# Attention residual rows: gathered from the output in place of an addition on GpSimd

## The edit

GpSimd's addition is gone. `xb` is gathered from the output, where the rows with the bias already stand once all source rows are scattered. The last four of these scatters all move to step 1, and the first gather of output rows waits for all of them. Because a target's edges may run over a tile's border, the gather for tile t waits until the scatter of results of tile t-3 has landed, and the scatter for tile t waits until the gathers up to tile t+2 have landed. One result is scattered per step, five steps behind, at the start of GpSimd's step.

```diff
-SRC_STEPS = 6
+SRC_STEPS = 1
...
             def x_rows(t):
                 wait(eng, cs_hd, t - 3)
-                wait(eng, cg_y, t - 3)
                 gather(xd[t % XR], x, dx_i[:, t:t + 1], N, c_x[t % 2])
...
             def step_c(tau, b):
+                if real(tau - 5):
+                    t = tau - 5
+                    for k in range(max(t, 0), min(t + 3, NT)):
+                        eng.wait_ge(c_xb[k % 2], dma_count(k, k % 2))
+                    wait(eng, cv_y, t + 1)
+                    wait(eng, c_out[t % 2], dma_count(t - 2, t % 2))
+                    scatter(out, drow_i[:, t:t + 1], y[t % YR], N, c_out[t % 2])
                 if real(tau + 2) and tau > 0:
                     x1_rows(tau + 2)
...
-                if real(tau - 1):
-                    t = tau - 1
-                    wait(eng, cv_y, t - 3)
-                    wait(eng, c_xd[1 - b], dma_count(t, 1 - b))
-                    eng.tensor_tensor(xb[t % XR], xd[t % XR], bo_sb[:, :], ALU.add).then_inc(cg_y, 1)
                 if real(tau + 3):
                     x_rows(tau + 3)
                 if 1 <= tau <= SRC_STEPS:
                     for t in range(*src_rows_of(tau)):
                         src_row(t)
-                for t in dst_rows_of(tau):
+                if real(tau - 2):
+                    t = tau - 2
                     if t == 0:
                         eng.wait_ge(cg_src, 16 * NT)
-                    wait(eng, cv_y, t + 1)
-                    wait(eng, c_out[t % 2], dma_count(t - 2, t % 2))
-                    scatter(out, drow_i[:, t:t + 1], y[t % YR], N, c_out[t % 2])
+                    wait(eng, cv_y, t - 3)
+                    wait(eng, c_xb[b], dma_count(t - 2, b))
+                    if t >= 3:
+                        wait(eng, c_out[(t - 3) % 2], dma_count(t - 3, (t - 3) % 2))
+                    gather(xb[t % XR], out, dx_i[:, t:t + 1], N, c_xb[b])
...
                     # VectorE, where y is made
-                    wait(eng, cg_y, t + 1)
+                    wait(eng, c_xb[q], dma_count(t, q))
                     eng.tensor_tensor(y[t % YR], banks[7][:, :], xb[t % XR], ALU.add).then_inc(cv_y, 1)
```

More of the change, by code:

```diff
@@ L361, in gnn_kernel @@
         d_dk, cg_src = sem("d_dk"), sem("cg_src")
-        c_x, c_xd, c_kv, c_out = (sems(n) for n in ("c_x", "c_xd", "c_kv", "c_out"))
+        c_x, c_xd, c_kv, c_out, c_xb = (sems(n) for n in ("c_x", "c_xd", "c_kv", "c_out", "c_xb"))
         (cv_mom, cs_rstd, cs_nb, cs_hd, cp_Td, cs_hTd, cv_hTd,
          cp_q, cv_q, cv_ks, cv_a, cp_aT, cs_aT, cv_fwd, cv_e, cp_E, cs_ex, cv_mask,
-         cs_carry, cv_vw, cp_cum, cv_den, cv_o, cp_oT, cs_oT, cp_y, cv_y, cg_y) = (
+         cs_carry, cv_vw, cp_cum, cv_den, cv_o, cp_oT, cs_oT, cp_y, cv_y) = (
             sem("c_" + n) for n in (
                 "mom rstd nb hd Td hTd_hi hTd_lo q qs ks a aTp aTs fwd e E ex mask "
-                "carry vw cum den o oTp oTs yp yv yg").split())
+                "carry vw cum den o oTp oTs yp yv").split())
         kv = nc.dram_tensor("kv_scratch", (EP, 2 * D), f32).ap()
```

## The program it belongs to

```python
h = relu(layernorm(x))
x = x + attention(h, edge_index)     # x after the first part

# attention(s, (src, tgt)), 8 heads of 64
q  = (s @ Wq.T + bq);  k, v = split(s @ Wkv.T + bkv)
a  = sum(q[tgt] * k[src]) * scale            # per edge and head
ex = exp(a - segment_max(a, tgt)[tgt])
o  = segment_sum(ex / segment_sum(ex, tgt)[tgt] * v[src], tgt)
return o @ Wo.T + bo
```

## The kernel as it stood

| what | value |
|---|---|
| median of 3 runs | 586.09 us |
| profiled execution, its time | 591.87 us |
| its span on the core | 589.9 us |
| busy over the span: PE, DVE, POOL, ACT | 82%, 77%, 58%, 45% |
| 465 to 475 us, attention: PE, DVE, ACT, POOL busy of 10 us | 9.90, 9.48, 5.30, 5.58 us |
| same stretch: granted clock, DMA share, GB/s | 1.00, 0.42, 129 |
| VectorE line 1525 makes the first and the last `y` | 409.7 us, 577.1 us |

### One profiled run, no edit

How to read it: one execution, slowest core, us unless ns; L and a number is a source line. 1 busy time by engine, 2 the same in 40 slices (tenths; PEclk the granted TensorE clock), 3 DMA queues, 4 the chain that set the end, 5 groups by cost and what they waited for, 6 DMA issues and landing times.

```text
span 589.9 us, 8206 instructions
## 1 busy us (share of the span) xinstructions
PE 482.7 (82%) x2265; PEld 271.0 (46%) x2265; DVE 454.1 (77%) x1154; ACT 266.5 (45%) x640; POOL 343.1 (58%) x314
## 2 busy tenths in 40 slices
PE   5769758775897599868888899569999999999971
PEld 2656425554776444424444444234454454454430
DVE  8756779896975557778887877557999999999740
ACT  0635435773555434433344434354654655655210
POOL 1686777777774443424667767545567665666110
PEclk9989959997879579989999999878999999999987
DMA  5899997878874567876777578524335434334000
GB/s 130 307 318 312 334 314 266 290 142 175 217 137 138 178 185 238 240 284 211 254 253 247 182 240 332 170 84 142 96 109 159 130 111 144 115 112 142 31 31 11
DMA packets 43947, 110.76 MB, mean 188 GB/s; under 512 B 10808, under 2 KB 11764, under 8 KB 43370
## 3 DMA queue, kind: packets, MB, share of 16 engines
q1 hardware_dynamic: 26622, 68.60, 35.3%
q0 software_dynamic: 17280, 41.63, 24.7%
HBM read 63.81 MB, written 52.02 MB: 196 GB/s over the span
## 4 chain that ended last, share of the span: by engine, by line
PE 48%; DVE 16%; DMA 15%; issue 8%; ACT 5%; POOL 4%; SPq 3%; DVEq 0%; POOLq 0%; ACTq 0%
PE bank L1014 22%; PE bank L1093 8%; DMA psort_scratch<-Pt,rank_s 4%; PE bank L1108 4%; DMA hs_o<-x_dram 3%; PE bank L1033 3%; DMA out_dram<-hs_o 2%; DVE qk L1497 2%; DMA Pt<-psort_scratch 2%; POOL hs_o L377 2%; PE bank L957 2%; PE bank L1025 2%; PE bank L985 1%; DMA base<-x_dram 1%; DMA XO<-x_dram,xidx 1%
## 5 line engine op out<-in xcount | busy, mean ns | idle before, releaser
L1014 PE MATMUL bank<-WT,hT 128*128 128x512 f16 x480 | 112.5, 385 | 18.8 <-issue 17.4
L1014 PEld LDWEIGHTS bank<-WT,hT 128*128 128x128 f16 x480 | 46.2, 99 | 71.0 <-issue 22.5
L1093 PE MATMUL bank<-WA,hs_o 128*128 128x512 f32 x160 | 75.5, 615 | 2.7 <-ACT hs_o L808 1.2
L1014 PE MATMUL bank<-WT,M 128*128 128x512 f16 x240 | 61.3, 410 | 1.9 <-DVE M L1379 1.5
L517 POOL DMA_INDIRECT XO<-x_dram,sx_i x20 | 22.3, 1113 | 54.6 <-DVE XO L1413 44.9
L1093 PEld LDWEIGHTS bank<-WA,hs_o 128*128 128x128 f32 x160 | 29.4, 194 | 34.1 <-issue 29.6
L517 POOL DMA_INDIRECT WT<-x1c_scratch,td x20 | 20.9, 1047 | 38.1 <-DMA WT<-x_dram,dx_i 32.8
L522 POOL DMA_INDIRECT out_dram<-WA,drow_i x20 | 20.4, 1020 | 33.0 <-DVE WA L1525 28.6
L1014 PEld LDWEIGHTS bank<-WT,M 128*128 128x128 f16 x240 | 25.0, 110 | 30.3 <-issue 8.2
L783 ACT ACTIVATE std<-mv,eps 128x1 f32<-128x1 f32 x20 | 5.9, 294 | 53.1 <-DVE mv L1429 53.1
L985 PE MATMUL bank<-WA,M 128*128 128x128 f32 x120 | 19.6, 304 | 12.5 <-DVE Pt L1297 7.8
(11 more groups left out here) (275 smaller groups left out, 1325.7 us busy)
## 6 DMA issues: line engine op xcount, KB each, us to landing
base<-x_dram SPq DMA_DIRECT2D x26, 512.0 KB, 5.8
out_dram<-base SPq DMA_DIRECT2D x26, 512.0 KB, 3.3
hs_o<-x_dram SPq DMA_DIRECT2D x13, 512.0 KB, 5.7
out_dram<-hs_o SPq DMA_DIRECT2D x13, 512.0 KB, 5.2
Pt<-psort_scratch SPq DMA_DIRECT2D x20, 256.0 KB, 4.7
x1c_scratch<-XO SPq DMA_DIRECT2D x20, 256.0 KB
kv_scratch<-xg SPq DMA_DIRECT2D x20, 256.0 KB, 3.8
kv_scratch<-vw_f SPq DMA_DIRECT2D x20, 256.0 KB, 3.3
```

The source lines that it names most:

```text
L1014: last = eng.matmul(bank[:, :], h_parts[:, a, k * C:(k + 1) * C], w_parts[w][:, c, k, :], start=(k == 0 and i == 0), stop=(k == 3 and i == 2))
L1093: last = eng.matmul(banks[7][:, :], oT[q][:, k * C:(k + 1) * C], wo_sb[:, k, :], start=(k == 0), stop=(k == 3))
```

## On the chip

The kernel now needs 2.4% more time.

The kernel takes 600.54 us (median of 10 runs) against 586.21 us: 1.0242 times the time before (95% interval 1.0210 to 1.0274), 14.3 us slower. The profiled execution has a span of 601.5 us.

A forecast was written before the change was run, and what follows sets the result against it. TensorE and VectorE were taken as nearly full, TensorE's chain holding steps near 8.6 us, with GpSimd's loop growing to about 9.5 us. 6 us of gain nearly cancelled 5 us of loss: 587 us, range 580 to 595.

The forecast's parts named there:

- GpSimd's loop would become longer than a step: GpSimd in the attention: five transfers of 1.02 us with 0.31 us gaps, 6.3 us, plus scatter waits, exceed the 8.6 us step.
- one landing costs 3.15 us: GpSimd's scatter wait: 3.15 us from a gather's end to work needing its rows; loop about 9.5 us over some 12 steps.
- The prediction's own way to a slower kernel: GpSimd's queue, 1.5 MB per step: gather lands 3.7 us and more after issue, loop 10 us, kernel 593 us; slower 0.38.
- a lead of keys and values over their reader: Key and value rows in the attention: landing 4.8 us before being read, the lead covers part of GpSimd's longer loop.
- taking the addition off GpSimd relieves VectorE: VectorE's product on line 1497, 691 ns alone but up to 2.42 us: estimated gain 0.5 us and more per step.
- 6 us of gain: Attention steps: at most some 0.3 us on each of 17 steps, 5 us, and 1 or 2 us near the end.
- a floor of 8.6 us per step: TensorE's chain in the attention would still hold a step near 8.6 us, limiting what VectorE's relief brings.
- 6 us of gain and 5 of loss: Whole kernel: 5 us of loss nearly cancel 6 us of gain; no change likeliest, within half a per cent 0.36.
- moved scatters do no harm: Scatters moved by the change: the prediction gave them no cost of their own and no size.

## Afterwards

### Why the prediction was wrong

The main cause of the 14.3 us is a round trip that GpSimd does not cover in this order of issue. Each scatter of results waits for the gather of output rows that is the instruction in front of it, and until those rows have landed GpSimd issues nothing else: 4.1 us per step. Its loop thus takes 10.47 us, while VectorE's products with the keys follow each other every 8.52 us as long as they need not wait. Keys and values are issued later and later, and from the eighth product on twelve products in a row start less than 0.1 us after their rows have landed. With the gather of keys and values and that of x rows put between the gather of output rows and the scatter that waits for it, every transfer and wait kept, the time came to 582.53 us, 0.9886 of the kernel before (4 runs, interval 0.9788 to 0.9985). With the waits taken away and the gather of output rows replaced by one of the same size from x, it came to 584.51 us.

- **That GpSimd's loop would become longer than a step: right.** Five issues of 1.02 us, gaps of 0.31 us and the landing were read from the trace of the kernel before. Five issues take 5.1 us and four gaps 1.2 us after the change as well.
- **That one landing costs 3.15 us, so that the loop is about 9.5 us: too small, the term that failed most.** Over 419 to 550 us GpSimd stood idle 53.8 us ahead of 13 scatters, 4.1 us each, in some steps 5.1 to 5.2, and the loop was 10.47 us. Forecast were 0.9 us over a step of 8.6 us, 11 us in 12 steps; 10.47 against 8.52 us makes 1.95 us, 23 us in 12 steps. The 3.15 us were read from a gather of x rows issued about 3 us behind that of keys and values. In the new kernel the x rows are issued 1.3 us behind keys and values and land 4.3 us after issue in the median, not 3.4, and the gather of output rows follows another 1.3 us behind. That the transfers ahead delay it is likely from this, but no run tests it alone. The prediction's own way to a slower kernel named 3.7 us and a loop of 10 us, and stopped at 593 us.
- **That a lead of keys and values over their reader would pay for some 6 of 11 us: too much.** In the step that the prediction read, they landed 5.7 us ahead. It reckoned 4.8, counting the landing from the end of the issue; the profile counts it from the start, as the eighth product of the new kernel shows, which began 3.5 us after the end of its issue with rows that took 4.4 us to land. After the change the lead was 3.6 us at the fifth product, when the first result is scattered, 1.9 us at the sixth, 0.5 us at the seventh, and nothing from the eighth on.
- **That taking the addition off GpSimd relieves VectorE: right, but worth more.** The product with the keys, up to 2.42 us before, takes 691 to 693 ns throughout, and VectorE's busy time is 15.6 us less. The forecast of 6 us of gain rested on a floor of 8.6 us per step. With the round trip covered or removed the steps are 8.5 us and the attention is 9 to 10 us shorter than before (192.6 and 193.5 against 202.3 us).
- **The sum.** Forecast were 6 us of gain and 5 of loss. Measured in the attention were 9 to 10 us of gain, which the two altered kernels show, and 21 to 22 us of loss, the difference between them and the kernel after (214.9 us). That leaves 12.6 us in the two profiled executions, most of the 14.3 us.
- **That moved scatters do no harm**, which the prediction took for granted, held in the attention: with them alone it took 202.4 us, against 202.3 before.

The Trainium skill, "DMA: Bandwidth & Descriptors", section "Anatomy of one DMA — SWDGE (gpsimd) path", gives a fixed part of about 2.0 us and bytes / 436e3 us for a transfer issued by GpSimd. By that a gather of 256 KB should take an estimated 2.6 us. The gather of rows that the first part changed, from its scratch tensor, agrees with its median of 2.7 us from issue to landing; the gather of output rows, with two others close ahead of it, takes 3.6 us.

### What to carry to other kernels

An engine that is 56 to 58% busy can still be the one that sets the step: add up its loop in program order, waits for landings included, before anything is moved onto it. When a transfer must wait for another on the same queue, put independent issues between them; here two issues of 1 us each, moved without taking anything away, were worth 22 us of the attention. A lead is worth only what remains at the moment when the longer loop begins: here 3.6 us, gone after three steps.

### What the runs showed of the hardware

GpSimd's addition, 1.28 us per step, lengthened the VectorE operations with two inputs in SBUF that ran beside it. In the kernel before these were the product with the keys (691 ns alone, up to 2.42 us), that with the values (682 ns alone, up to 2.16 us) and once a subtraction (280 ns alone, 1.96 us); with GpSimd's step shifted by the moved scatters it was the scan (479 to 1271 ns in the mean). VectorE's product on line 1462, with one input in PSUM, ran beside the addition in ten steps of the kernel with the moved scatters, and all twenty took 691 to 692 ns. GpSimd's issues of transfers had no such effect: in the kernel with the other order of issue 14 of the 20 products with the keys ran beside an issue, and all took 691 to 693 ns. The Trainium skill, "GPSIMD Engine Reference", section "1. Specifications", states contention on the SBUF interfaces with VectorE instructions that have two SBUF inputs, and these traces agree.

In the kernel after, the waits ahead of the scatters at 441.81, 472.94 and 504.47 us were 5.1 to 5.2 us and not 3.6 to 4.4. They lie 31 us apart. In each of the three the trace has one packet of 16 KB in an instruction queue (q8), between 438 and 439, 468 and 469, 498 and 499 us, while the gathers of that step were under way; keys and values of the latter two steps landed 6.3 us after issue and not 4.4. A further such packet, between 541 and 542 us, went with a wait of 4.1 us. No run tests whether these packets lengthen the waits.
